# A decoder kernel: the tail of the first attention moved to a step of its own and to another PSUM bank

**Profile.** One profiled execution on the slowest core, in us unless ns is written; L12 is line 12 of the kernel. 1 busy time (PEld: TensorE's weight loads), 2 busy tenths in 40 slices (PEclk: granted clock), 3 DMA queues, 4 the chain that ended last, 5 costly groups with the idle time before them and its releaser, 6 DMA issues. The chain is left out here.

```text
span 1650.4 us, 35595 instructions
## 1 busy us (share of the span) xinstructions
PE 1339.3 (81%) x13578; PEld 920.0 (56%) x13578; DVE 1044.2 (63%) x2600; ACT 775.3 (47%) x1427; POOL 674.3 (41%) x1211
## 2 busy tenths in 40 slices
PE   3777789889988987788877987789777988997674
PEld 1455456556655654466545755466544666665552
DVE  3455566676657775776757775676767676656353
ACT  2334345645645455455545555446545555533131
POOL 3433323432642345333553345333553444443431
PEclk9976689999989999999999999999999999898555
DMA  5100001000000000010000100001000100100000
GB/s 134 43 7 7 8 8 31 8 1 14 1 8 13 20 7 8 8 32 8 1 8 14 26 7 8 8 14 25 2 1 8 26 1 7 26 1 14 18 2 13
DMA packets 43289, 24.63 MB, mean 15 GB/s; under 512 B 23408, under 2 KB 42992, under 8 KB 43120
## 3 DMA queue, kind: packets, MB, share of 16 engines
q1 hardware_dynamic: 40704, 21.43, 5.0%
q10 hardware_dynamic: 2416, 0.91, 0.2%
HBM read 20.24 MB, written 2.10 MB: 14 GB/s over the span
## 5 line engine op out<-in xcount | busy, mean ns | idle before, releaser
L868 ACT ACTIVATE P<-pR 120x512 f32<-120x512 f32 (+1 forms) x384 | 208.4, 594 | 297.8 <-PE pR L550 297.3
L1058 POOL TENSOR_TENSOR rstd<-ve,half 128x1 f32<-128x1 f32 x96 | 54.8, 571 | 521.9 <-DVE ve L1315 521.9
L1226 DVE TENSOR_TENSOR sc<-pR,mask 128x480 f32<-128x480 f32 x256 | 155.8, 650 | 117.9 <-PE pR L519 56.4
L1236 DVE TENSOR_REDUCE smax<-sc 128x8 f32<-128x960 f32 (+1 forms) x192 | 224.9, 1172 | 3.5 <-DVE dcol L1443 0.4
L653 PE MATMUL pY<-w,ffn_buf 128*128 128x128 f32 (+1 forms) x1536 | 215.8, 284 | 10.4 <-DVE ffn_buf L1391 10.4
L653 PEld LDWEIGHTS pY<-w,ffn_buf 128*128 128x128 f32 (+1 forms) x1536 | 192.8, 195 | 22.2 <-issue 15.1
L997 POOL TENSOR_SCALAR split<-qk 128x128 f16<-128x128 f32 (+1 forms) x288 | 89.9, 337 | 194.2 <-ACT vaug L843 141.1
L853 ACT ACTIVATE splitT<-pM 128x1024 f16<-128x1024 f16 x96 | 98.3, 1024 | 100.5 <-PE pM L490 99.9
L1226 DVE TENSOR_TENSOR sc<-pR,causal 128x512 f32<-128x512 f32 x128 | 82.2, 684 | 99.4 <-POOL Pq L1035 59.1
L563 PE MATMUL pO<-P,vaug 120*32 120x128 f32 (+1 forms) x3072 | 122.9, 309 | 4.3 <-ACT P L868 4.1
L563 PEld LDWEIGHTS pO<-P,vaug 120*32 120x32 f32 (+1 forms) x3072 | 90.9, 123 | 46.3 <-issue 32.0
(11 more groups left out here) (258 smaller groups left out, 2956.2 us busy)
## 6 DMA issues: line engine op xcount, KB each, us to landing
mask_twice<-in_mask SPq DMA_DIRECT2D x32, 120.0 KB, 3.1
x0T<-in_xT SPq DMA_DIRECT2D x8, 256.0 KB, 2.8
x<-in_x SPq DMA_DIRECT2D x8, 256.0 KB, 2.9
out<-yout SPq DMA_DIRECT2D x8, 256.0 KB, 2.5
ctxBT<-in_ctxT SPq DMA_DIRECT2D x8, 240.0 KB, 2.8
ctxET<-in_ctxT SPq DMA_DIRECT2D x8, 240.0 KB, 2.8
mask<-in_mask SPq DMA_DIRECT2D x8, 240.0 KB, 3.0
ffn_buf<-in_w SPq DMA_DIRECT2D x1, 1408.0 KB, 8.2
```

What stands on the lines that cost most here:

```text
L868: act.activation(P[0:mw(st), j, :, :], bank_of("T", k, j)[0:mw(st), :].rearrange("p (g c) -> p g c", g=NQ), ACT.Exp).then_inc(s_exp, 1)
L1226: dve.tensor_tensor(sc[:, j, :, 0:m], bank_of("S", k, j)[:, 0:NQ * m].rearrange("p (g c) -> p g c", g=NQ), mask.unsqueeze(1).to_broadcast( ...
L1236: dve.tensor_reduce(smax[:, u % 2, js, :], sc[:, js, :, 0:mw(st)], AX.X, ALU.max).then_inc(s_max, 1)
```

**Starting point.**

| | before |
|---|---|
| median of 3 runs | 1650.03 us (1646.59 to 1651.75) |
| the profiled execution: its own time | 1652.2 us |
| the profiled execution: span in the trace | 1650.4 us |
| TensorE matmul busy | 1339.3 us (81%) |
| TensorE weight load busy (overlaps) | 920.0 us (56%) |
| VectorE busy | 1044.2 us (63%) |
| ScalarE busy | 775.3 us (47%) |
| GpSimd busy | 674.3 us (41%) |
| mean granted TensorE clock | 0.897 |

**Task.**

```python
scores = where(causal, einsum('bnhd,bmhd->bhnm', q, k) / sqrt(Dh), -inf)
att_t = softmax(scores)                                   # 2 segments: all of the causal part
out_t = einsum('bhnm,bmhd->bhnd', att_t, v)
awc = att.reshape(b, H, r, seg, L) * exp(index_decays)[None, :, None, :, None]
pcs = awc.sum(axis=-2)                                    # column sums of each segment
w = carried(pcs) ; w = w / (w.sum(-1) + 1e-5)             # segment 0 feeds segment 1
kv = einsum('bhrs,bshd,bshe->brhde', w, k, v)
out_lin = einsum('brlhd,brhde->bhrle', qc, kv)            # the linear part
y = tw * out_t + (1 - tw) * out_lin
return y.reshape(b, L, d) @ Wc.T
```

**Modification.** Values, transposes, the scaling by 1/z and the column sums of an A slot stay at lag 3 in pO. The products kv and lin, the transposed sum and the output product move to lag 4 and to the bank pB, the layernorm's last operation to lag 5. While an A slot is at lag 4, all gate and value products of the experts go through pA. The cross slots keep their lags and pO. The buffers of q, k and v get six turns for four, some semaphores are split by the kind of slot, and the schedule has three steps more, all before step 27: each B slot of the first three groups starts one step later after its A slots.

```diff
-DEEP = 4
+DEEP = 6
-ORDER = [("A", 0, 0), ("B", 0, 4), ("A", 1, 8), ("B", 1, 12), ("A", 2, 16), ("B", 2, 20)] + \
-    [(st, n, 24 + 12 * at + late) for at in range(5) for ...] + [("E", 5, 84), ("E", 6, 93), ("E", 7, 102)]
+ORDER = [("A", 0, 0), ("B", 0, 5), ("A", 1, 9), ("B", 1, 14), ("A", 2, 18), ("B", 2, 23)] + \
+    [(st, n, 27 + 12 * at + late) for at in range(5) for ...] + [("E", 5, 87), ("E", 6, 96), ("E", 7, 105)]
-UNITS = [[(13, False), (15, True), (16, True), (17, True), (18, True), (19, False)],
+UNITS = [[(14, False), (16, False), (18, True), (19, True), (20, True), (21, False)],
...
+def bank_of_product(t, x):
+    c = SLOT_AT.get(t - 4)
+    return 0 if c and c[0] == "A" else x % 2
...
+        def expert_bank_free(eng, what, n, c):
+            if BEFORE[what, n, c] is None:
+                return
+            what, n, c = BEFORE[what, n, c]
+            if what == "G":
+                eng.wait_ge(s_gelu, n * NC + (c + 1))
+            elif what == "V":
+                eng.wait_ge(s_h, n * NC + (c + 1))
+            else:
+                eng.wait_ge(s_res["A"], n * NB + (c + 1))
...
             def back_kv(slot):
                 pe.wait_ge(s_vp, 2 * (n * NB + (b + 1)))
-                pe.matmul(pO[:, 0:128], qk32[0:SEG, u % DEEP, 1, :], vp[:], start=True, stop=True)
+                expert_bank_free(pe, "C", n, b)
+                pe.matmul(pB[:, 0:128], qk32[0:SEG, u % DEEP, 1, :], vp[:], start=True, stop=True)
...
             def step(t):                                     # TensorE
+                f, g, h, v, c = (slot_at(t - lag) for lag in (0, 1, 2, 3, 4))
+                first, last = v and v[0] == "A", c and c[0] == "A"
                 if g: scores_split(g)
+                if last: back_kv(c)
                 expert_gate(gates, 0)
                 expert_value(alone, 0)
                 if v: values(v)
                 expert_gate(gates, 1)
                 expert_value(alone, 1)
                 if g: scores(g, 0)
+                if last: back_lin(c)
                 if v: back_oT(v)
...
-                if early: back_yT(v)
-                if v: back_pcs(v)
+                if v and not first: back_yT(v)
+                if last: back_yT(c)
+                if first: back_pcs(v)
...
-                if early: back_out(v)
-                if v: back_pcs_T(v)
+                if v and not first: back_out(v)
+                if last: back_out(c)
+                if first: back_pcs_T(v)
...
                 if g: scores(g, 1)
-                if v: back_kv(v)
                 misc_product(t, 1)
...
-                if v: back_lin(v)
                 expert_value(joined, 2)
                 if h: scores_T(h, 1)
-                if v and not early: back_yT(v)
...
-                if v and not early: back_out(v)
...
             def step(t):                                     # VectorE
                 if GATES.get(t - 1): expert_weigh(rest, 1)
+                if last: back_kvm(c)
                 expert_hidden(alone, 0)
-                if c: last_norm(c)
+                if d and d[0] == "A": last_norm(d)
+                if c and not last: last_norm(c)
                 expert_hidden(alone, 1)
                 if g: scores(g, 0)
+                if last: back_ylin(c)
                 if v: back_y(v)
...
-                if early: back_res(v)
-                if v: back_vp(v)
+                if v and not first: back_res(v)
+                if last: back_res(c)
+                if first: back_vp(v)
...
-                if v: back_kvm(v)
...
-                if v: back_ylin(v)
...
-                if v and not early: back_res(v)
                 if g: maxima(g, 1)
```

More of the change, by code:

```diff
@@ L40, in reach @@
     eng.wait_ge(sem, value)
-ORDER = [("A", 0, 0), ("B", 0, 4), ("A", 1, 8), ("B", 1, 12), ("A", 2, 16), ("B", 2, 20)] + \
-    [(st, n, 24 + 12 * at + late) for at in range(5) for st, n, late in (("A", 3 + at, 0), ("E", at, 4), ("B", 3 + at, 8))] + \
-    [("E", 5, 84), ("E", 6, 93), ("E", 7, 102)]
+ORDER = [("A", 0, 0), ("B", 0, 5), ("A", 1, 9), ("B", 1, 14), ("A", 2, 18), ("B", 2, 23)] + \
+    [(st, n, 27 + 12 * at + late) for at in range(5) for st, n, late in (("A", 3 + at, 0), ("E", at, 4), ("B", 3 + at, 8))] + \
+    [("E", 5, 87), ("E", 6, 96), ("E", 7, 105)]
 IN = {(st, n): t for st, n, t in ORDER}
@@ L56, in expert_units @@
     return gates, values
-HALVES = [[(29 + 12 * at + 2 * unit, False) for unit in range(6)] for at in range(4)]
-UNITS = [[(13, False), (15, True), (16, True), (17, True), (18, True), (19, False)],
-         [(21, False), (23, True), (24, True), (25, True), (26, True), (27, False)]] + HALVES + \
-    [[(77, False), (79, False), (81, False), (83, True), (84, True), (85, True)],
-     [(89, True), (90, True), (91, True), (92, True), (93, True), (94, True)]]
+HALVES = [[(32 + 12 * at + 2 * unit, False) for unit in range(6)] for at in range(4)]
+UNITS = [[(14, False), (16, False), (18, True), (19, True), (20, True), (21, False)],
+         [(23, False), (25, False), (27, True), (28, True), (29, True), (30, False)]] + HALVES + \
+    [[(80, False), (82, False), (84, False), (86, True), (87, True), (88, True)],
+     [(92, True), (93, True), (94, True), (95, True), (96, True), (97, True)]]
 GATES, VALUES = expert_units()
@@ L67 @@
 W = [IN["E", n] + 7 for n in range(NG)]
-XT = [(X[n] - 1, 0) if n == 2 else (X[n] - 2, 2) for n in range(NG)]
 def misc_products():
@@ L75, in misc_products @@
         x, y, w = X[n], Y[n], W[n]
-        for place, entry in ((XT[n], ("xT", 0, n)), ((x - 1, XT[n][0] - x + 2), ("router", 0, n)),
+        for place, entry in (((x - 2, 2), ("xT", 0, n)), ((x - 1, 0), ("router", 0, n)),
                              ((y + 1, 1), ("agent", 1, n)), ((y + 1, 2), ("agent", 2, n)),
@@ L101, with expert_bank_uses @@
 SLOTS = list(SLOT_AT.values())
+def bank_of_product(t, x):
+    c = SLOT_AT.get(t - 4)
+    return 0 if c and c[0] == "A" else x % 2
+def expert_bank_uses():
+    uses = []
+    for t in range(T_END):
+        c = SLOT_AT.get(t - 4)
+        uses += [(1, "C", c[2], c[1])] if c and c[0] == "A" else []
+        for what, unit in (("G", GATES.get(t)), ("V", VALUES.get(t))):
+            uses += [(bank_of_product(t, x), what, unit[0], 4 * unit[1] + x) for x in range(4)] if unit else []
+    return uses
+EXPERT_USES = expert_bank_uses()
+EXPERT_BANK = {use[1:]: use[0] for use in EXPERT_USES}
+BEFORE = {use[1:]: next((u[1:] for u in EXPERT_USES[:at][::-1] if u[0] == use[0]), None)
+          for at, use in enumerate(EXPERT_USES)}
 END = {(st, n): k for st, b, n, k, u in SLOTS if b == NB - 1}
@@ L235, in decoder @@
         ylin = sb("ylin", [128, 128])
-        yT = sb("yT", [128, 128])
+        yT, yT_A = sb("yT", [128, 128]), sb("yT_A", [128, 128])
         res = sb("res", [128, 2, 128])
@@ L287, in decoder @@
         s_rz, s_rzt, s_yo = sem("s_rz"), sem("s_rzt"), sem("s_yo")
-        s_rl, s_pcs, s_vp, s_kv, s_kvm, s_lin, s_lin_ev = (sem(n) for n in (
-            "s_rl", "s_pcs", "s_vp", "s_kv", "s_kvm", "s_lin", "s_lin_ev"))
+        s_rl, s_pcs, s_vp, s_kv, s_kvm, s_rsum, s_lin, s_lin_ev, s_ylin = (sem(n) for n in (
+            "s_rl", "s_pcs", "s_vp", "s_kv", "s_kvm", "s_rsum", "s_lin", "s_lin_ev", "s_ylin"))
         s_y = sem("s_y")
-        s_yT, s_yT_ev, s_proj_out = sem("s_yT"), sem("s_yT_ev"), sem("s_proj_out")
-        s_res, s_resb, s_stat, s_mv, s_ve, s_rstd = (sem(n) for n in ("s_res", "s_resb", "s_stat", "s_mv", "s_ve", "s_rstd"))
+        s_yT, s_yT_ev, s_proj_out, s_res, s_stat, s_mv, s_ve, s_rstd = (
+            {st: sem(n + st) for st in "AX"}
+            for n in ("s_yT", "s_yT_ev", "s_proj_out", "s_res", "s_stat", "s_mv", "s_ve", "s_rstd"))
+        s_resb = sem("s_resb")
         s_ln = {"A": sem("s_lnA"), "B": sem("s_lnB"), "E": sem("s_lnE")}
@@ L337, in bank_free, with expert_bank, qkv_free, kind @@
                     eng.wait_ge(s_ddve, DDVE * n + {2: 1, 3: 3, 5: 7, 6: 8, 7: 9, 9: 13, 10: 14, 11: 18}[part])
+        def expert_bank(what, n, c):
+            return (pA, pB)[EXPERT_BANK[what, n, c]]
+        def expert_bank_free(eng, what, n, c):
[8 more added lines that the diff above has]
+                eng.wait_ge(s_res["A"], n * NB + (c + 1))
+        def qkv_free(eng, k):
+            reach(eng, s_pv, k - DEEP + 1)
+            reach(eng, s_lin, a_slots(k - DEEP + 1))
+        def kind(st):
+            return "A" if st == "A" else "X"
+        def count(slot):
+            return a_slots(slot[3]) + 1 if slot[0] == "A" else cross_slots(slot[3]) + 1
         def heads(t):
@@ L559, in values @@
                 pe.wait_ge(s_proj_ev, 2 * k + 2)
-                reach(pe, s_res, k)
+                reach(pe, s_res["X"], cross_slots(k))
+                reach(pe, s_vp, 2 * a_slots(k))
                 for g in range(NQ):
@@ L598, in back_kv @@
                 st, b, n, k, u = slot
-                if st != "A":
-                    return
                 pe.wait_ge(s_vp, 2 * (n * NB + (b + 1)))
```

(94 more changed lines are left out.)

**Forecast.** The prediction took bank pO's serial chain through the first attention's tail to set the step's length. Gains of 36 and 31 us (67) against costs of 24 and 12 us gave net -31 us: 1619 us, range 1580 to 1660.

**Outcome.** Faster: a run takes 2.9% less time than it did.

| | before | after |
|---|---|---|
| median | 1649.17 us (4 runs) | 1600.51 us (4 runs, 1596.04 to 1608.39) |
| ratio after / before, 95% | | 0.971 [0.9667, 0.9753] |
| the profiled execution: own time, span | 1652.2, 1650.4 us | 1608.39, 1606.6 us |

A forecast was written before the change was run, and what follows sets the result against it.

The forecast's parts named there:

- The bank as the bound: First attention's slot-finishing steps: pO passes through the whole tail in series, its chain setting the step's length, 17.3 us a step.
- Waits in the tail: TensorE's waits for kvm (13.0), the sum (13.7), pcs (2.0) and a third of yT's (7) nearly vanish: 36 us gain.
- The wait for yo: TensorE's 61.7 us wait before the pcs sums halves, as VectorE no longer ends the step behind TensorE's last product: 31 us.
- The three steps: Three more steps early in the schedule cost an estimated 8 us each, not their 17.3 us: 24 us.
- The experts' single bank: In steps using pB for the tail, experts have only pA, each gate or value waiting for the last's reading: 12 us.
- The sum: Whole kernel: 67 us of gain against 24 us for three steps and 12 us for the experts, net -31 us.
- The way to slower: kvm and ylin ahead of yo on VectorE add up to 42 us, three steps cost 52: 1708 us; slower 0.22.

The follow-up runs named there:

- half of the move: Kernel after with kv, lin and the sum back at lag 3, still in pB, experts in pA alone at lag 3 or 4: 1613.58 us, ratio 0.9743.
- the bank alone: Kernel before with the A slots' tail at its old places but in pB, experts in pA alone there, deeper buffers, split semaphores: 1650.24 us, ratio 0.998.

**Why the prediction was right, and where its steps were not.**

The forecast was 1619 us, 31 us of gain; 1600.51 us were measured, 48.7 us of gain. An A slot is one sequence in the first attention. In the kernel before, its lag 3 is the step in which all of its output is made: values, column sums pcs, the products kv and lin, then the sum, its transpose, the copy yT of that, the output product and the residual. yo is the values scaled by VectorE, which TensorE needs ahead of the column sums.

The main cause: at the end of such a step, transposed sum, its copy, output product and residual were a row of short dependent operations on three engines, between which TensorE and VectorE had no other work: over the 32 A slots TensorE waited 20.1 us for the copy and VectorE 63.0 us for the output product. Moving just these a step later, with kv and lin left in the old step and with the costs of the schedule and of the experts' single bank included, gives a ratio of 0.9743 [0.9703, 0.9782], 42.5 us of the change's 48.7. With the bank and the deeper buffers changed and the tail left in its step, the ratio was 0.998 [0.9957, 1.0004]. The four steps of a group's A slots went from 75.5 to 64.3 us in the middle of the kernel; the step behind them, which now holds the last tail, grew from 14.15 to 16.36.

- **The bank as the bound.** The prediction said that the bank pO, passed on in series, set the step's length. The series is right, the bank is not: with the tail put into the other bank but left in its step the kernel took 1650.24 us, ratio 0.998; even with the experts' single bank, 5.8 us alone, set against it, that leaves some 9 us for the bank, if the two add.
- **Waits in the tail, 36 us forecast.** TensorE's waits for kvm, the sum, pcs and yT were 48.8 us and are 9.5, so 39 went. The parts differ: the wait for yT went almost wholly (20.1 to 0.7 us), where a third was put down; that for the sum fell only from 13.7 to 8.8. And they are not prices: with kv and lin left in the old step, TensorE still waits 19.4 us for kvm's operations and pcs (15.0 before), and 42.5 us of gain are there all the same.
- **The wait for yo, 31 us forecast.** It fell by 28.3 us, 61.7 to 33.4. The reason given, that VectorE no longer ends the step behind TensorE's last product, is the step of the prediction that failed. Putting product and residual back at the end of the step, ahead of VectorE's maxima, but a step later and in the second bank, leaves the ratio at 0.9707 and the wait at 34.5 us. And letting the maxima pass the residual in the kernel before gave 10 us and a wait of 52.0 us. What the change did is that the product is not late any more: VectorE's wait for the residual of the A slots fell from 63.0 us to 5.5, and to 15.3 with product and residual put back. That wait is no price either: the maxima ahead of the residual took it to 23.5 us for 10 us of gain.
- **The three steps, 24 us forecast.** Alone they cost 15.5 us, ratio 1.0094 [1.0065, 1.0123]. That a hole costs far less than its step, 17.3 us, was right.
- **The experts' single bank, 12 us forecast.** Alone it costs 5.8 us, ratio 1.0035 [1.0012, 1.0059].
- **The sum.** Forecast were 67 us of gain against 36 of cost. The two costs measured alone make 21 us, and 48.7 + 21 is 70 us of gain, if the parts add up, which no run shows. By that the costs were 15 us too high, which is most of the 18 us between forecast and result. That the gain came out near 70 us is in part luck: it was added up from waits, and a wait's length was not its price here. The experts' single bank alone brought 23.6 us of new waits for 5.8 us of time, and took 10.5 us off the wait for yo while the kernel became no faster.
- **The way to slower** was that kvm and ylin (the operations on kv and lin), now ahead of yo on VectorE, would lengthen the wait for yo. They are six operations, 1.5 us in one step of the timeline for the 1.3 put down, but the wait became shorter. With them put back to the old step it was 33.0 us for 33.4, so standing ahead of yo they did not lengthen it.

Still open: which link of the row counts most. Its order on VectorE alone gave 10 us; no run moved the copy of yT alone ahead of the exponentials in the old step. Why the wait for yo falls is not shown either: VectorE's wait for GpSimd's Pq, ahead of yo, fell with it from 83.8 us to 37.3 (44.0 with half of the move, 46.9 with the product put back, 77.1 with the maxima first), and what shortened that was not tested. Nor is the share of kv and lin known: whole and half move give 0.971 and 0.9743, and their intervals overlap; the half move also keeps the experts on one bank for longer (39.6 us of waits for pA against 34.5).

**What to carry to other kernels.**

When short dependent operations alternate between engines at the end of a software-pipelined step, give them a stage of their own, so that other work lies between them: here a tail that takes 6.0 us instead of 2.6 from sum to residual is faster overall. Another buffer did not do it while the row stayed in one step, and an engine's order around one member got only a part. An empty slot in the schedule, and a buffer given up by other work, are to be priced by what no other work fills, not by their whole length or by all the waits that they show: three steps of 17.3 us cost 15.5 us here, and 23.6 us of new waits cost 5.8.

**What the runs showed of the hardware.**

TensorE's granted clock differed from run to run as well as from kernel to kernel: 20 executions of the kernel before on one chip had means of 0.874 to 0.900 of 2.4 GHz. Windows of the kernel before, after, and before with the three extra steps alone (window, length, PE busy, granted clock, DMA): first the start up to the first A slot of group 3, then groups 4 to 6.

```profile
24.00:414.00 390.00, 320.14 (x3138) 0.86 0.05 13
...
607.00:1170.00 563.00, 469.83 (x5093) 0.96 0.05 12
```

```profile
24.00:403.00 379.00, 317.93 (x3149) 0.81 0.05 14
...
594.00:1133.00 539.00, 458.04 (x5099) 0.98 0.05 13
```

```profile
24.00:429.00 405.00, 328.37 (x3154) 0.79 0.05 13
625.00:1188.00 563.00, 471.36 (x5091) 0.96 0.05 12
```

The same start in the kernel before with the maxima first, and the same middle groups in the half move:

```profile
24.00:409.00 385.00, 319.34 (x3137) 0.80 0.05 14
```

```profile
598.00:1137.00 539.00, 465.06 (x5091) 0.96 0.05 13
```

With the extra steps the start ran at 0.79 to 0.81 where the profile before had 0.86. But on the old schedule it ran at 0.80 with the maxima first, and at 0.82 with the bank alone and with the experts' single bank alone, so the lower clock cannot be put down to the extra steps, nor their 15.5 us to the clock. TensorE's busy time there is 8.2 us longer with the extra steps alone (328.37 for 320.14) and not in the kernel after (317.93), which has them too. In the middle the change went with a rise from 0.96 to 0.98, and 11.8 of the 24 us that this stretch lost are TensorE's busy time, not its idle time. The half move passes the same groups in the same 539 us at 0.96, the clock of before, so that gain does not hang on the clock.

In the kernel after, the stretch from 101 to 214 us had TensorE busy 95.72 of 113 us at a granted clock of 0.55, mostly at the lower level of 1.2 GHz:

```profile
101.00:214.00 113.00, 95.72 (x843) 0.55 0.03 8
```

So a matmul engine that is busy by the profile can still be on the lower level, and its waits and its busy time have to be read together with the clock of the stretch.
